# First attention unit, its weight splits and its first rows moved into the last graph batch, with loads reordered at the start of the graph stage

### What is the reference?

```python
# stage 1, per batch b of 8: graph attention with 20 neighbour keys, two directions
self_feat = concat(x, cond) @ W_self.T + b_self                    # 512 x 512
for d in range(2):
    qh, kh = self_feat @ Wq[d].T + bq[d], self_feat[:, :20] @ Wk[d].T + bk[d]
    aff = where(labels(adj, d) > 0, qh . kh / sqrt(32), -9e15) + label_bias   # 16 heads, 20 keys
    out += softmax(aff) @ self_feat[:, :20] @ Wout[d] + bout[d]
x = x + relu(self_feat + out)
# stage 2, per batch: full self-attention, 16 heads of 32, 512 x 512 scores
h = gamma(w) * layernorm(x) + beta(w)
q, k, v = split(h @ Wqkv.T + bqkv)
out = (softmax(q @ k.T) / sqrt(512)) @ v
h1 = out @ Wp.T + bp + x
return gamma(w) * layernorm(h1) + beta(w) + h1
```

### What does the change do?

The tensors of the attention block now lie at fixed addresses over tensors of the graph block that are dead when they are written (`REGIONS`), and the attention block's semaphores exist from the start. In the last graph step the engines split the q and k weights, and SyncE loads the first rows. After that step come the projections of unit 0 (before the last graph attention), the v weights' split, the projections of unit 1, 16 raw scores with their maxima, two value tiles between them, and the first shift. The last two value tiles and the split of the output projection's weights go into the first batch of the attention block. The graph block no longer waits for its last stores at its end; GpSimd does so at the start of the attention block. At the start of the graph block SyncE issues the load of batch 1's rows (`load_first(1)`) first, and `load_adj(1)` ahead of the 36 small loads of `load_v(0)`; the loads of `bp`, `gcol` and `bcol` come last. In the last batch of the graph block the row scaling moves from VectorE to ScalarE and the additions of `bp` from VectorE to GpSimd. `la` names the attention block's semaphores.

```diff
+REGIONS = (("w", 4 * 4 * FC * D), ("rows", 3 * 4 * FC * N + 4 * 2 * P), ("stack0", 4 * (2 * B * HK + 2 * FC * HK + N)),
+           ("stack1", 2 * 4 * FC * N), ("out", 2 * 4 * FC * N), ("acc", 4 * NT * D),
+           ("end", 0))
...
+            def load_w(k):
+                sp.dma_start(raw[k], d["wqkv_t"][:, k, :].rearrange("(c p) o -> p c o", p=P)).then_inc(w_in[k], 16)
+            def first_rows():
+                sp.wait_ge(s["sf_ready"], 4 * B)
+                sp.wait_ge(s["xl_done"], 4 * B)
+                sp.wait_ge(s["adj_step"], 5 * B)
+                sp.wait_ge(s["t_stored"], 32)
+                for part in range(2):
+                    two = slice(2 * part, 2 * part + 2)
+                    for k, dst in enumerate((t["hh"], t["hl"])):
+                        sp.dma_start(dst[:, two, :].bitcast(F32), d["t_rows"][0, k, :, two, :]
+                                     ).then_inc((la["t_in0"], la["t_in1"])[part], 16)
...
+            def stacks(c, half):
+                for ready, src, dst, rows, done in (
+                        (la["qh_done"], qh, (sq0, sq1)[c], (0, 2 * DH), "stq"), (la["ql_done"], ql, (sq0, sq1)[c], (DH,), "stq"),
+                        (la["kh_done"], kh, (sk0, sk1)[c], (0, DH), "stk"), (la["kl_done"], kl, (sk0, sk1)[c], (2 * DH,), "stk")):
+                    sp.wait_ge(ready, c + 1)
+                    for r in rows:
+                        for j in (2 * half, 2 * half + 1):
+                            sp.dma_start(dst[r:r + DH, j, :].bitcast(F32), src[DH * j:DH * j + DH, :].bitcast(F32)
+                                         ).then_inc(la["%s%d%d" % (done, c, half)], 16)
...
+                    first_rows()
                 sp.wait_ge(s["att_mm"], 8 * b)
...
+            sp.wait_ge(s["xl_done"], 4)
+            load_first(1)
             load_m(0)
+            sp.dma_start(bcol3[:, :, :], d["bqkc"]).then_inc(la["ld_c"], 16)
+            sp.wait_ge(s["adj_step"], 5)
+            load_adj(1)
+            sp.wait_ge(s["set_up"], 4)
+            load_v(0)
+            load_x(0)
+            sp.wait_ge(s["sc_ready"], 4)
+            load_m(1)
             sp.dma_start(bp[:, :], d["bp"].partition_broadcast(P)).then_inc(s["bp_in"], 16)
             for c in range(FC):
                 for k, dst in enumerate((gcol, bcol)):
                     sp.dma_start(dst[:, c, :], d["gb_rows"][:, k, c * P:(c + 1) * P].rearrange("b p -> p b"),
                                  allow_slow_non_contiguous=True).then_inc(s["gb_in"], 16)
-            sp.wait_ge(s["set_up"], 4)
-            load_v(0)
-            load_x(0)
-            sp.wait_ge(s["xl_done"], 4)
-            load_first(1)
-            sp.wait_ge(s["adj_step"], 5)
-            load_adj(1)
-            sp.wait_ge(s["sc_ready"], 4)
-            load_m(1)
             steps(sp, step)
+            sp.wait_ge(la["w_lo"], 2 * FC)
+            load_w(2)
+            sp.wait_ge(s["sc_ready"], 4 * B)
+            stacks(0, 0)
             reload_x(B - 1)
+            stacks(0, 1)
             store_t(B - 2, 4 * B - 4)
+            sp.wait_ge(s["att_done"], 4 * B)
+            stacks(1, 0)
+            sp.wait_ge(la["sh_lo"], 1)
+            sp.dma_start(sq0[3 * DH + 1:3 * DH + 2, 0:2, :].bitcast(F32).rearrange("o k (n c) -> o (k n) c", c=P),
+                         sht[:, 1, :].bitcast(F32)).then_inc(la["shrow_lo"], 16)
             store_t(B - 1, 4 * B)
-            sp.wait_ge(s["h_stored"], 16 * B)
-            sp.wait_ge(s["t_stored"], 32 * B)
         @block.gpsimd
...
             def step(b, par, last):
                 if not last:
...
+                    split_lo()
                 if not (isinstance(b, int) and b == 1):
...
+            pool.wait_ge(s["sc_ready"], 4 * B)
+            pool.wait_ge(s["hb_done"], 4 * B - 4)
+            nc.gpsimd.memset(sk0[3 * DH:, :, :].bitcast(F32), 1.0).then_inc(la["ones_set"], 1)
+            pool.wait_ge(la["ones_set"], 1)
             lo_rows(B - 2)
+            pool.wait_ge(s["att_done"], 4 * B)
+            pool.wait_ge(s["hl_done"], 4 * B - 4)
+            nc.gpsimd.memset(sk1[3 * DH:, :, :].bitcast(F32), 1.0).then_inc(la["ones_set"], 1)
+            pool.wait_ge(la["ones_set"], 2)
             back(B - 1)
-            for f in (0, 2):
-                pool.wait_ge(s["hh_done"], 4 * (B - 1) + f + 1)
-                nc.gpsimd.tensor_tensor(houtl[:, f, :], hout[:, f, :], houth[:, f, :].bitcast(F32),
-                                        ALU.subtract).then_inc(s["hl_done"], 1)
+            for i in range(NT):
+                add_bp(B - 1, i)
+            lo_rows(B - 1)
...
+            def project(c, which):
+                if c == 1:
+                    for half in range(2):
+                        act.wait_ge((stq, stk)[which][half], STK)
+                elif which == 0:
+                    act.wait_ge(la["ld_c"], 16)
+                act.wait_ge((la["q_ready"], la["k_ready"])[which], c + 1)
+                nc.scalar.activation((qh, kh)[which][:, :], bank[:, which, :], ACT.Identity,
+                                     bias=bcol3[:, which, c:c + 1]).then_inc((la["qh_done"], la["kh_done"])[which], 1)
...
+                        split_hi(*divmod(i, FC))
+                if last:
+                    for f in range(1, FC):
+                        split_hi(1, f)
                 if not last:
...
+            project(0, 0)
+            project(0, 1)
+            act.wait_ge(s["sc_ready"], 4 * B)
+            for f in range(FC):
+                split_hi(2, f)
             store_h(B - 2)
             for i in range(TILES):
                 hi_weights(B - 1, i)
                 if i >= 1:
                     scale_ln(B - 2, i - 1)
                     hi_rows(B - 2, i - 1)
+            project(1, 0)
+            project(1, 1)
             normalise(B - 1)
-            act.wait_ge(s["t_stored"], 32 * (B - 1))
             for f in range(FC):
-                act.wait_ge(s["ho_done"], f + 1)
-                nc.scalar.activation(houth[:, f, :], hout[:, f, :], ACT.Copy).then_inc(s["hh_done"], 1)
+                if f == 2:
+                    values(0)
+                scale_ln(B - 1, f)
+                hi_rows(B - 1, f)
+            shift_hi()
+            values(1)
             store_h(B - 1)
...
+                else:
+                    split_lo(1)
...
+            lo_part(0, 0)
+            lo_part(0, 1)
+            split_lo(2)
             attention(B - 1, 1)
             residual_ln(B - 1)
-            dve.wait_ge(s["gb_in"], 16 * 2 * FC)
-            dve.wait_ge(s["hl_done"], 4 * (B - 1))
-            for f in range(FC):
-                dve.wait_ge(s["lnt_ready"], 4 * (B - 1) + f + 1)
-                nc.vector.tensor_scalar(hout[:, f, :], bank[:, 2 + f, :], gcol[:, f, B - 1:B], bcol[:, f, B - 1:B],
-                                        ALU.mult, ALU.add).then_inc(s["ho_done"], 1)
-            for f in (1, 3):
-                dve.wait_ge(s["hh_done"], 4 * (B - 1) + f + 1)
-                nc.vector.tensor_tensor(houtl[:, f, :], hout[:, f, :], houth[:, f, :].bitcast(F32),
-                                        ALU.subtract).then_inc(s["hl_done"], 1)
-            for i in range(NT):
-                nc.vector.tensor_tensor(xn[:, i, :], xn[:, i, :], bp[:, :], ALU.add).then_inc(s["hb_done"], 1)
+            lo_part(1, 0)
+            lo_part(1, 1)
+            for slot in range(16):
+                maximum(slot)
+                if slot == 12:
+                    shift_lo()
...
+            def project(c, which, f):
+                if c == 0:
+                    pe.wait_ge(la["w_lo"], FC * which + f + 1)
+                    if which == 0 and f % 2 == 0:
+                        pe.wait_ge((la["t_in0"], la["t_in1"])[f // 2], 32)
+                col = slice(which * D + c * P, which * D + (c + 1) * P)
+                last = mm3(nc, bank[:, which, :], t["wqkh"][:, f, col], t["wqkl"][:, f, col],
+                           t["hh"][:, f, :], t["hl"][:, f, :], f == 0, f == FC - 1)
+                if f == FC - 1:
+                    last.then_inc((la["q_ready"], la["k_ready"])[which], 1)
...
+            def raw_scores(slot):
+                half, e = divmod(slot, 8)
+                k, n = divmod(e, NT)
+                if e == 0:
+                    pe.wait_ge(stq[half], STK)
+                    pe.wait_ge(stk[half], STK)
+                if slot >= 2:
+                    pe.wait_ge(la["emax_done"], slot - 1)
+                nc.tensor.matmul(bank[:, 6 + slot % 2, :], sq0[0:3 * DH, 2 * half + k, n * P:(n + 1) * P],
+                                 sk0[0:3 * DH, 2 * half + k, :], start=True, stop=True).then_inc(la["e_ready"], 1)
...
             steps(pe, step)
-            attention(B - 1, True)
+            for which in range(2):
+                for f in range(FC):
+                    project(0, which, f)
+            ln_t(B - 2, 1)
+            pe.wait_ge(la["ql_done"], 1)
+            pe.wait_ge(la["kl_done"], 1)
+            attention(B - 1, False)
```

(190 more changed lines are left out.)

156 lines of the change are left out of this document (97 added, 59 removed).

### What did one profiled run look like?

How to read it: one execution, slowest core, us unless ns; L and a number is a source line. 1 busy time by engine, 2 the same in 40 slices (tenths; PEclk the granted TensorE clock), 3 DMA queues, 4 the chain that set the end, 5 groups by cost and what they waited for, 6 DMA issues and landing times.

```text
span 1400.0 us, 20331 instructions
## 1 busy us (share of the span) xinstructions
PE 1250.8 (89%) x6100; PEld 829.7 (59%) x6100; DVE 899.2 (64%) x1462; ACT 612.7 (44%) x1072; POOL 868.3 (62%) x554
## 2 busy tenths in 40 slices
PE   7878799999999428989999999999999999999983
PEld 5345577777777325646666656656655656656551
DVE  3542778777776634656766766667666667667655
ACT  1321343445343222544555455455454455455452
POOL 1113557676774511666787787787786787787743
PEclk9989999999999757999999999999999999999997
DMA  9664054445442363342443443433433433533410
GB/s 339 250 179 158 29 180 168 144 165 215 167 153 102 144 240 75 84 111 65 104 133 88 121 116 86 131 103 97 135 93 87 130 100 96 134 90 99 112 48 30
DMA packets 104452, 178.58 MB, mean 128 GB/s; under 512 B 38832, under 2 KB 48368, under 8 KB 99104
## 3 DMA queue, kind: packets, MB, share of 16 engines
q1 hardware_dynamic: 92240, 143.12, 33.1%
q10 hardware_dynamic: 12112, 34.24, 8.1%
HBM read 81.04 MB, written 45.38 MB: 90 GB/s over the span
## 4 chain that ended last, share of the span: by engine, by line
PE 32%; DVE 12%; POOL 6%; issue 6%; DMA 4%; ACT 3%; SPq 1%; ACTq 1%; DVEq 0%; POOLq 0%
PE a_bank L1624 6%; PE a_bank L1575 6%; PE a_bank L1588 5%; DVE rden L1450 5%; PE a_bank L67 4%; PE a_bank L68 4%; PE a_bank L69 4%; DVE mx L1432 4%; POOL acc L1152 3%; DMA out_y<-h 2%; PE a_bank L1635 2%; DMA h<-h_rows 1%; ACT pt L1314 1%; DVE rden L1458 1%; DMA hl<-t_rows 1%
## 5 line engine op out<-in xcount | busy, mean ns | idle before, releaser
L1432 DVE TENSOR_REDUCE mx<-a_bank 128x1 f32<-128x512 f32 x512 | 342.0, 674 | 251.1 <-PE a_bank L1588 247.8
L1314 ACT ACTIVATE pt<-a_bank 128x512 f32<-128x512 f32 x512 | 300.3, 597 | 372.3 <-PE a_bank L1575 327.6
L1152 POOL TENSOR_TENSOR acc<-acc,pt 128x1024 f32<-128x1024 f32 x120 | 286.5, 2388 | 26.7 <-ACT pt L1314 19.1
L1575 PE MATMUL a_bank<-sq_stack,sk_stack 98*128 98x512 f32 x512 | 219.9, 429 | 16.2 <-issue 7.5
L1588 PE MATMUL a_bank<-sk_stack,sq_stack 96*128 96x512 f32 x512 | 217.4, 425 | 7.5 <-DVE mx L1432 7.1
L1147 POOL TENSOR_TENSOR acc<-pt 128x1024 f32<-128x1024 f32 x60 | 143.6, 2394 | 93.5 <-PE a_bank L1635 67.3
L1575 PEld LDWEIGHTS a_bank<-sq_stack,sk_stack 98*128 98x128 f32 x512 | 97.0, 189 | 113.0 <-issue 72.4
L887 PE MATMUL g_bank<-m,sf 128*128 128x320 f32 x512 | 147.5, 432 | 0.8 <-issue 0.8
L1588 PEld LDWEIGHTS a_bank<-sk_stack,sq_stack 96*128 96x128 f32 x512 | 98.8, 193 | 56.7 <-DVE mx L1432 40.8
L1450 DVE RECIPROCAL rden<-a_bank 128x128 f32<-128x128 f32 x128 | 120.5, 944 | 17.9 <-PE a_bank L1618 17.9
L1624 PE MATMUL a_bank<-pt,v 128*32 128x512 f32 x1024 | 124.6, 605 | 0.0
(11 more groups left out here) (179 smaller groups left out, 2414.0 us busy)
## 6 DMA issues: line engine op xcount, KB each, us to landing
sq_stack<-qh SPq DMA_DIRECT2D x256, 64.0 KB, 2.0
sk_stack<-kh SPq DMA_DIRECT2D x256, 64.0 KB, 2.1
m<-m_rows SPq DMA_DIRECT2D x8, 1280.0 KB, 6.7
xraw<-in_x_t SPq DMA_DIRECT2D x8, 1024.0 KB, 9.5
xn<-in_x SPq DMA_DIRECT2D x8, 1024.0 KB, 5.2
h_rows<-xn ACTq DMA_DIRECT2D x8, 1024.0 KB, 4.8
t_rows<-houth SPq DMA_DIRECT2D x8, 1024.0 KB, 3.9
t_rows<-houtl SPq DMA_DIRECT2D x8, 1024.0 KB, 6.2
```

Source lines behind the costliest of these rows:

```text
L1152: nc.gpsimd.tensor_tensor(acc[:, two, :], acc[:, two, :], pt[:, step + 1, two, :], ALU.add).then_inc(s["sum_done"], 1)
L1314: nc.scalar.activation(pt[:, i, 2 * half + k, :], bank[:, k, :], ACT.Exp).then_inc(s["exp_done"], 1)
L1432: nc.vector.reduce_max(mx[:, half, k, n:n + 1], bank[:, 2 + e % 2, :], AX).then_inc(s["emax_done"], 1)
L1575: nc.tensor.matmul(bank[:, k, :], sk[0:3 * DH + 2, c % 2, j, i * P:(i + 1) * P], sq[0:3 * DH + 2, c % 2, j, :], start=True, stop=True).the ...
```

### How fast was the old version?

| what | value |
|---|---|
| measured, three runs | 1398.59, 1399.41, 1403.67 us (median 1399.41) |
| the profiled execution's own time | 1402.01 us |
| its span in the trace | 1400.0 us |
| PE busy | 1250.8 us (89%) |
| VectorE, GpSimd, ScalarE busy | 899.2, 868.3, 612.7 us |
| mean granted clock of PE | 0.958 of full speed |

### Faster or slower?

Run time went down by 3.6%.

The changed kernel takes 1351.76 us, the median of four runs from 1346.53 to 1355.45 us; the kernel before takes 1400.26 us, the median of four. The ratio is 0.9644, with a 95% interval of 0.9621 to 0.9668: it is faster by 3.3% to 3.8%.

A forecast was written before the change was run, and what follows sets the result against it. PE was taken to bound most of the span, with the change acting where PE is starved. The terms summed as 1399.4 - 49 + 6 - 11 = 1345 us; 1344 us was predicted, range 1332 to 1358 us.

The forecast's parts named there:

- The bridge from the last graph batch to unit 0: Last graph batch to first attention unit: splits, loads and projections leave the path, unit 0 starts earlier, removing 47 to 52 us.
- the added splits and products fit into waits of the last graph step: Last graph step: splits, loads and projections fit into its waits; only transposes, maxima, shift and block change stay behind the normalisation.
- The value tile: First attention batch: the value tile moved there gives back about 3 us.
- The late stacks: First attention batch: late stacks and the output weights' split, beside the last stores, give back 2 to 5 us together.
- The start of the graph block: Batch 1's rows load first, so batch 0's softmax can start about 14 us earlier; 11 us counted as removed.
- The later loads of gamma and beta: Start of the graph block: these may delay batch 2's rows, one reason for counting 11 us.
- The way to the other side: Added splits, copies and small transfers lengthen last graph step and first attention batch beyond savings: near 1410 us; slower, 0.03.

### Why was the prediction right, and which terms were off?

The prediction was 1344 us, in a range of 1332 to 1358 us; measured were 1351.76 us. The direction and the mechanism held. The main cause of the gain is that the preparation of attention's first unit (unit 0) no longer stands in a row behind the graph block: it now runs beside the last graph softmax, graph attention and normalisation. From the last graph scores to unit 0, a stretch called the bridge below, the kernel takes 55.6 instead of 101.0 us, and 35.3 of these 45.4 us are idle time of PE that went away. With the loads, splits and stores left as changed but all products of the preparation put back at the start of the attention block, the kernel took 1380.08 us. The second cause is the order of the loads at the start, worth 10 us by itself.

The forecast added up to a removal of 54 us; the two traces give 46.4 us and the medians 48.5 us. Of the 7.6 us that the traces lack, 3.6 us lie in the bridge, 3.3 us in unit 0 and 0.6 us at the start. The sum gives 1345 us, and 1344 us was stated.

**The bridge from the last graph batch to unit 0 (forecast: 47 to 52 us removed, 49 us in the sum; measured: 45.4).** The forecast left the end of the last normalisation where it was (492.7 us) and put 17.5 us behind it: 12.5 us for 16 maxima, 2 us for the delay by PE's transposes, and 3 us for the shift and the change of blocks. That adds up to unit 0 at 510.2 us and 47.5 us removed, so 1.5 us of the miss are arithmetic. The 17.5 us were right in size: the normalisation ends at 484.90 us (481.98 + 2.92) and unit 0 starts 17.0 us later. The pace of the maxima was not the one forecast, but it cost nothing:

```profile
481.98 2.92 ACT L757 ACTIVATE ln<-xn,nmr,rstd 128x512 f32<-128x512 f32 x4
...
482.79 1.96 DVE L990 TENSOR_REDUCE keep<-g_bank 128x1 f32<-128x512 f32 x3
...
489.41 0.69 DVE L990 TENSOR_REDUCE keep<-g_bank 128x1 f32<-128x512 f32 x1 [3.62 <-PE g_bank L1169]
...
497.09 1.96 DVE L990 TENSOR_REDUCE keep<-g_bank 128x1 f32<-128x512 f32 x3
```

The 16 maxima take 16.3 us (482.79 to 499.05), since PE's transposes hold VectorE for 3.62 us and the matmuls of a value tile stand between the raw scores behind them. But they start 2.1 us before the normalisation ends and so end 14.2 us behind it, where 14.5 us were forecast.

The step that failed is that the added splits and products fit into waits of the last graph step; their cost there was put at nothing. The last normalisation ends 38.6 us behind the last scores, against 36.0 us before. These 2.6 us, the 1.5 us of arithmetic and the 0.5 us by which the rest came out shorter make the 3.6 us. The last graph attention, on PE, first before and then after:

```profile
468.53 1.97 PE L908 MATMUL g_bank<-ident,e 128*128 128x128 f32 x8 [11.21 <-POOL e L583]
...
473.02 0.48 PE L67 MATMUL g_bank<-wth,vdiag 128*128 128x512 f32 x1
...
482.80 1.25 PE L934 MATMUL g_bank<-ident,ot 128*128 128x128 f32 x8 [0.42 <-DVE xn L800]
```

```profile
458.86 1.94 PE L1086 MATMUL g_bank<-ident,e 128*128 128x128 f32 x8 [4.76 <-POOL e L672]
...
462.33 0.77 PE L106 MATMUL g_bank<-wth,vdiag 128*128 128x512 f32 x1 [1.52 <-DVE wtl L938]
...
474.56 1.25 PE L1112 MATMUL g_bank<-ident,ot 128*128 128x128 f32 x8 [0.43 <-DVE xn L950]
```

It starts 12.5 us behind the last scores instead of 11.8 us, and from its first to its last row it takes 15.7 instead of 14.3 us. Nine of its 24 large matmuls come 0.43 us apart after the change; before, all come about 0.23 us apart, because only transposes stood in the time of the lower granted clock. The other 0.4 us lie in the normalisation. No run took these 2.6 us apart.

**What the bridge consisted of.** The 21.32 us that PE waited ahead of the first projection looked like the largest piece. With every product back in the prelude (1380.08 us) that wait was 5.97 us, and the bridge was 13.2 us shorter than in the kernel with only its loads reordered. Bringing projections, stacks and two value tiles forward gave another 18.0 us, the maxima and the shift 11.6 us. So 29.6 us came from products that PE had to make in either place: in the last graph step they fill gaps that PE had. The remaining 2.6 us lie between the kernel before and the one with its loads reordered, which have the same program there and differ in PE's granted clock (0.81 and 0.94 from the first projection to the first raw score). With the raw scores, maxima and shift alone put back the kernel took 1359.04 us, 7.3 us above the whole change.

**Unit 0 (forecast: 5 to 8 us given back; measured: 9.3).** The value tile was sized right: 12 matmuls at 0.23 us are 2.8 us, and with the stores drained ahead of it unit 0 takes 23.5 us against 20.4 us before. The late stacks were named but counted at 2 to 5 us together with the split of the output weights, and the lateness that goes away with the stores drained is 6.2 us. The last 2 MB of rows and the 1 MB load of the output weights go out on SyncE just ahead of the stack copies. The 64 KB copies of `ql` land after 5.3 and 7.8 us instead of 2.0 us; ScalarE waits 5.47 us for the second, and PE 4.05 us for ScalarE. The Trainium skill, in "DMA: Bandwidth & Descriptors", section "Queues, rings and completion order", states that each DMA engine consumes the descriptors of a queue in their order; by that rule the copies stand behind the megabytes issued before them. The trace agrees for the two stores, issued at 497.94 and 499.31 us, which land after 5.3 and 8.1 us and so ahead of every copy. The load issued at 501.46 us lands after 12.1 us, at 513.6 us, when the first copies have been in place since 510.3 us: landings are not in the order of issue. The DMA engines are 99% busy from 499 to 513 us, and no run separates a copy's place in the queue from that load.

**The wait for the last stores.** Leaving it out was counted as part of the bridge's gain. It brought nothing: with both of SyncE's waits put back the kernel took 1352.69 us, which can't be told from 1351.76 us. PE then waits 8.34 instead of 3.60 us ahead of unit 0, which starts 3.7 us later, and 6.2 us come back inside it.

**The start of the graph block (forecast: 11 us; measured: 10.4).** This term was right, and so was its reason. GpSimd takes the low half of batch 1's rows before the softmax of batch 0, and those rows were loaded behind 45 smaller transfers (`bp`, `gcol`, `bcol` and the 36 of `load_v(0)`). GpSimd starts on them at 108.82 us instead of 126.01 us, 17 us earlier where 14 us were forecast. With the order of the loads alone changed, the kernel took 1389.9 us, 10.2 us less than before. The later loads of gamma and beta do delay batch 2's rows, for which ScalarE waits 3.95 us at 145.76 us.

**The way to the other side** was that added work would lengthen the last graph step and the first attention batch by more than it saves. Both grow, but by less: VectorE is busy for 29.7 instead of 20.4 us from the last scores to the transposes of the last rows, mostly in waits that it had, and the stretch takes 38.7 us against 36.1 us before. Unit 0 gives back 9.3 us.

### What carries over to other kernels?

When a block starts by preparing its first unit, the preparation's whole length can lie on the path, and not only the wait that the profile shows for its first load: compare the start of the first unit with the end of the block before, and ask which of the products between them fit into waits of that block. Then price what they add there; here it was 2.6 us. Look at what is issued on a queue before the first transfer of each batch; here loading a batch's rows and labels ahead of 45 smaller transfers was worth 10 us. Releasing stores from a block's end gained nothing here, because the next block's small copies were then late.

### What was not expected of the hardware?

Small copies suffer more than the total traffic suggests: at a DMA share of 0.49 and 134 GB/s over unit 0, 64 KB copies still took three times their usual 2.0 us, with the megabytes in one burst just before them: from 499 to 513 us the DMA share was 0.99. PE's granted clock also fell to the lower of its two levels, 1.2 GHz, behind a wait that the change had already shortened from 11.21 us: PE had run at full clock up to 450 us and then waited 4.76 us for GpSimd's last weights, and the next stretches of the changed kernel read (columns as in the windows above):

```profile
440.00:450.00 10.00, 10.00 (x42) 7.53 (x42) 8.96 (x11) 3.35 (x6) 5.98 (x5) 1.00 0.88 316
450.00:460.00 10.00, 5.24 (x33) 4.58 (x32) 9.50 (x13) 4.60 (x8) 9.94 (x7) 0.87 0.19 46
460.00:470.00 10.00, 8.48 (x33) 6.69 (x32) 5.46 (x8) 6.23 (x11) 4.63 (x4) 0.62 0.83 264
```

There the last graph attention runs at a mean of 0.62 of full clock: matmuls that come 0.23 us apart at full clock are 0.43 us apart. Filling the gap ahead of it with the first projections did not keep the clock up.
